# A vision tower with a mixture of experts: who adds the down-projected pairs of the last two images, and where they are stored from

### What does this kernel compute?

```python
# n = rows of h (256 per image), 16 experts, h = 128, c = 256
w = softmax(masked gates)                      # (n, 16)
q, k, v = sum_e w[:, e] * (x @ proj[e])        # for q_proj, k_proj, v_proj
attn = softmax(q @ k.T / sqrt(128))
o = attn @ v                                   # (n, 128)
z = einsum('ne,nh->enh', w, o)
out = einsum('enh,ehc->nc', z, o_proj)         # sum over the 16 experts
h = h + out
```

### Which lines change?

For every fourth pair of the last two images (j = 3, 7, 11, 15) VectorE adds both experts, one after the other, and ScalarE and GpSimd skip it. Pairs 7 and 15 are the last of their tile: before them VectorE adds GpSimd's partial sum to its own, and with the last expert it writes the result. GpSimd's final add and its store are gone; the sync engine's queue stores. Image 15 has its own result buffer, its own normalised shares and its own mixed values (`late_result`, `late_share`, `late_o`), and the instructions that make the latter two stand earlier in ScalarE's and VectorE's order.

```diff
+        late_result = (result, m_xn)
+        late_share = (share_n, fallback)
+        late_o = ((mo_t_hi[:, :], mo_t_lo[:, :]), (mx_hi[:, 0, :], mx_lo[:, 0, :]))
+        LATE_TURN = EXPERTS // 2
+        def vector_alone(j):
+            return j % 4 == 3
+        def late_steps(at, pairs):
+            return ((late_steps(0, EXPERTS) if at else 0)
+                    + sum(1 + vector_alone(j) + (j % LATE_TURN == LATE_TURN - 1) for j in range(pairs)))
+        def late_terms(at, pairs):
+            return (late_terms(0, EXPERTS) if at else 0) + sum(not vector_alone(j) for j in range(pairs))
...
@@ sync engine
+            for at in range(2):
+                for t in range(TT):
+                    sp.wait_ge(late_step, late_steps(at, LATE_TURN * (t + 1)))
+                    sp.dma_start(out[LATE + at, t * P:(t + 1) * P, :], late_result[at][:, t, :])\
+                        .then_inc(late_stored, 16)
+            sp.wait_ge(late_stored, 16 * 2 * TT)
...
@@ GpSimd, late_sums
                 for j in range(DOWNS):
+                    if vector_alone(j):
+                        continue
                     e, t = late_pair(j)
+                    k = late_terms(at, j)
+                    pool.wait_ge(late_scaled, k + 1)
...
-                    if e == EXPERTS - 2:
-                        pool.wait_ge(late_step, DOWNS * at + j + 1)
-                        pool.wait_ge(late_added, DOWNS * at + j + 1)
-                        pool.wait_ge(stored, 16 * (LATE + TT * at))
-                        nc.gpsimd.tensor_tensor(result[:, t, :], parts[:, 0, t, :], parts[:, 1, t, :],
-                                                ALU.add).then_inc(late_summed, 1)
-                        pool.wait_ge(late_summed, TT * at + t + 1)
-                        pool.dma_start(out[b, t * P:(t + 1) * P, :], result[:, t, :]).then_inc(stored, 16)
...
@@ ScalarE, last_body
                 late_scale(LATE, 9, 12)
+                act.wait_ge(mixed, b + 1)
+                nc.scalar.activation(late_o[1][0], attn_bank[:, 0:ROWS], ACT.Copy).then_inc(mo_hi_done, 1)
                 late_scale(LATE, 12, DOWNS)
-                act.wait_ge(mixed, b + 1)
-                act.wait_ge(down_done, DOWNS * b)
-                nc.scalar.activation(mo_t_hi[:, :], attn_bank[:, 0:ROWS], ACT.Copy).then_inc(mo_hi_done, 1)
                 late_scale(b, 0, DOWNS)
...
@@ VectorE, late_add
+                    last_turn = e == EXPERTS - 2
+                    if last_turn:
+                        dve.wait_ge(late_step, done)
+                        dve.wait_ge(late_added, late_terms(at, j))
+                        nc.vector.tensor_tensor(before, before, parts[:, 1, t, :], ALU.add).then_inc(late_step, 1)
+                        done += 1
+                    dve.wait_ge(down_done, DOWNS * b + j + 1)
+                    for i in range(1 + vector_alone(j)):
+                        if e or i:
+                            dve.wait_ge(late_step, done)
+                        to = late_result[at][:, t, :] if last_turn and i else parts[:, 0, t, :]
+                        nc.vector.scalar_tensor_tensor(out=to, in0=late_bank[j % 4][:, i * COLS:(i + 1) * COLS],
+                                                       scalar=late_share[at][:, t, e + i:e + i + 1], in1=before,
+                                                       op0=ALU.mult, op1=ALU.add).then_inc(late_step, 1)
+                        before = parts[:, 0, t, :]
+                        done += 1
...
@@ VectorE, last_body
                 late_add(LATE, 0, 3)
                 attention_max(b)
-                late_add(LATE, 3, DOWNS)
-                split_mixed(b)
-                dve.wait_ge(late_scaled, DOWNS)
-                normalise_shares(b)
+                late_add(LATE, 3, 9)
+                normalise_shares(b, late_share[1])
+                late_add(LATE, 9, 13)
+                split_mixed(b, *late_o[1])
+                late_add(LATE, 13, DOWNS)
                 late_add(b, 0, DOWNS)
...
@@ TensorE, late_down
-                    positive(pe, late_scaled, DOWNS * at + j - 3)
+                    if at or j >= 4:
+                        gone = (at, j - 4) if j >= 4 else (0, DOWNS + j - 4)
+                        if vector_alone(j):
+                            pe.wait_ge(late_step, late_steps(gone[0], gone[1] + 1))
+                        else:
+                            pe.wait_ge(late_scaled, late_terms(gone[0], gone[1] + 1))
```

More of the change, by code:

```diff
@@ L291, in build @@
         late_term = raw[:, 1, :].rearrange("p (s c) -> p s c", s=4)
+        late_result = (result, m_xn)
+        late_share = (share_n, fallback)
+        late_o = ((mo_t_hi[:, :], mo_t_lo[:, :]), (mx_hi[:, 0, :], mx_lo[:, 0, :]))
         LATE = IMAGES - 2
+        LATE_TURN = EXPERTS // 2
         def late_pair(j):
-            return 2 * (j % (EXPERTS // 2)), j // (EXPERTS // 2)
+            return 2 * (j % LATE_TURN), j // LATE_TURN
+        def vector_alone(j):
[5 more added lines that the diff above has]
+            return (late_terms(0, EXPERTS) if at else 0) + sum(not vector_alone(j) for j in range(pairs))
         def last_images(b):
@@ L356, in build @@
         late_added = sem("late_added")
-        late_summed = sem("late_summed")
+        late_stored = sem("late_stored")
         summed = sem("summed")
@@ L1367, in late_sums @@
                 for j in range(DOWNS):
+                    if vector_alone(j):
+                        continue
                     e, t = late_pair(j)
+                    k = late_terms(at, j)
+                    pool.wait_ge(late_scaled, k + 1)
                     if e:
-                        pool.wait_ge(late_scaled, DOWNS * at + j + 1)
-                        pool.wait_ge(late_added, DOWNS * at + j)
-                        nc.gpsimd.tensor_tensor(parts[:, 1, t, :], parts[:, 1, t, :], late_term[:, j % 4, :],
+                        pool.wait_ge(late_added, k)
+                        nc.gpsimd.tensor_tensor(parts[:, 1, t, :], parts[:, 1, t, :], late_term[:, k % 4, :],
                                                 ALU.add).then_inc(late_added, 1)
                     else:
-                        pool.wait_ge(late_scaled, DOWNS * at + j + 1)
-                        nc.gpsimd.tensor_copy(parts[:, 1, t, :], late_term[:, j % 4, :]).then_inc(late_added, 1)
-                    if e == EXPERTS - 2:
-                        pool.wait_ge(late_step, DOWNS * at + j + 1)
-                        pool.wait_ge(late_added, DOWNS * at + j + 1)
-                        pool.wait_ge(stored, 16 * (LATE + TT * at))
-                        nc.gpsimd.tensor_tensor(result[:, t, :], parts[:, 0, t, :], parts[:, 1, t, :],
-                                                ALU.add).then_inc(late_summed, 1)
-                        pool.wait_ge(late_summed, TT * at + t + 1)
-                        pool.dma_start(out[b, t * P:(t + 1) * P, :], result[:, t, :]).then_inc(stored, 16)
+                        nc.gpsimd.tensor_copy(parts[:, 1, t, :], late_term[:, k % 4, :]).then_inc(late_added, 1)
             def body(b, project, front):
@@ L1401, in _ @@
             bodies(pool, body)
-            pool.wait_ge(stored, 16 * (LATE + 2 * TT))
+            pool.wait_ge(stored, 16 * LATE)
         @block.scalar
@@ L1424, in late_scale @@
                 for j in range(first, last):
+                    if vector_alone(j):
+                        continue
                     e, t = late_pair(j)
[L1426 to L1429, removed]
+                    k = late_terms(at, j)
+                    act.wait_ge(late_step, late_steps(at, j + 1))
+                    positive(act, late_added, k - 3)
+                    nc.scalar.activation(late_term[:, k % 4, :], late_bank[j % 4][:, COLS:2 * COLS], ACT.Copy,
+                                         scale=late_share[at][:, t, e + 1:e + 2]).then_inc(late_scaled, 1)
             def last_body(b):
@@ L1522, in attention_max, with normalise_shares @@
                     .then_inc(m_bias_done, 1)
-            def normalise_shares(b):
+            def normalise_shares(b, to=share_n):
                 dve.wait_ge(m_exp, b + 1)
@@ L1528, in normalise_shares, with split_mixed @@
                 dve.wait_ge(m_inv_done, b + 1)
-                nc.vector.tensor_tensor(share_n[:, :, :], share[:, 0, :, :],
+                nc.vector.tensor_tensor(to[:, :, :], share[:, 0, :, :],
                                         m_inv[:, :].unsqueeze(2).to_broadcast([P, TT, EXPERTS]),
                                         ALU.mult).then_inc(share_n_done, 1)
-            def split_mixed(b):
+            def split_mixed(b, high=mo_t_hi[:, :], low=mo_t_lo[:, :]):
                 dve.wait_ge(mo_hi_done, b + 1)
-                nc.vector.tensor_tensor(mo_t_lo[:, :], attn_bank[:, 0:ROWS], mo_t_hi[:, :].bitcast(F32),
+                nc.vector.tensor_tensor(low, attn_bank[:, 0:ROWS], high.bitcast(F32),
                                         ALU.subtract).then_inc(mo_lo_done, 1)
```

(12 more changed lines are left out.)

### What does the profiler show before the change?

One profiled execution on the slowest core, in us unless ns is written; L12 is line 12 of the kernel. 1 busy time (PEld: TensorE's weight loads), 2 busy tenths in 40 slices (PEclk: granted clock), 3 DMA queues, 4 the chain that ended last, 5 costly groups with the idle time before them and its releaser, 6 DMA issues. The chain is left out here.

```text
span 1477.5 us, 34290 instructions
## 1 busy us (share of the span) xinstructions
PE 1400.1 (95%) x11780; PEld 1302.5 (88%) x11780; DVE 1134.5 (77%) x2668; ACT 476.1 (32%) x1586; POOL 421.6 (29%) x408
## 2 busy tenths in 40 slices
PE   2799999999999999978999999999999999999995
PEld 1688898888888889978999999999999999999994
DVE  3777777777777777778888778887888788878854
ACT  2266555565555655664200110011000110011014
POOL 1555555555555555542000000000000000000007
PEclk8799999999999999998999999999999999999998
DMA  6634544555555554243100000000000000000000
GB/s 222 152 88 111 120 117 113 123 116 123 123 118 119 119 120 103 73 130 111 43 8 1 7 7 7 0 7 7 7 0 7 7 7 0 7 7 7 0 8 15
DMA packets 88749, 91.01 MB, mean 62 GB/s; under 512 B 13196, under 2 KB 83407, under 8 KB 88703
## 3 DMA queue, kind: packets, MB, share of 16 engines
q1 hardware_dynamic: 72779, 70.17, 19.4%
q10 hardware_dynamic: 13716, 13.73, 3.8%
q0 software_dynamic: 2208, 6.50, 1.5%
HBM read 39.99 MB, written 8.43 MB: 33 GB/s over the span
## 5 line engine op out<-in xcount | busy, mean ns | idle before, releaser
L1660 PE MATMUL bank<-me,mx_hi 128*128 128x384 f32 x2048 | 532.8, 341 | 0.0
L1660 PEld LDWEIGHTS bank<-me,mx_hi 128*128 128x128 f32 x2048 | 370.2, 188 | 19.5 <-DVE mx_lo L464 0.3
L1513 DVE SCALAR_TENSOR_TENSOR part<-bank,share,part 128x384 f32<-128x384 f32 x448 | 276.1, 617 | 114.7 <-PE bank L1660 101.3
L1660 PE MATMUL bank<-me,mx_lo 128*128 128x384 f32 x1024 | 345.0, 337 | 0.0
L723 POOL TENSOR_TENSOR rotated<-own_part,other_part 128x512 f32<-128x512 f32 x128 | 162.7, 1293 | 254.4 <-DVE other_part L976 164.8
L816 ACT ACTIVATE prob<-masked,neg_max 128x128 f32<-128x128 f32 x512 | 197.9, 391 | 2.1 <-DVE neg_max L990 2.1
L1660 PEld LDWEIGHTS bank<-me,mx_lo 128*128 128x128 f32 x1024 | 192.6, 188 | 0.0
L1556 DVE SCALAR_TENSOR_TENSOR out_part<-bank,share_n,out_part 128x256 f32<-128x256 f32 x392 | 169.8, 478 | 12.9 <-PE bank L1705 9.5
L1397 POOL TENSOR_TENSOR work<-out_part 128x512 f32<-128x512 f32 x14 | 18.0, 1289 | 526.0 <-DVE out_part L1556 526.0
L1176 PE MATMUL bank<-x_hi,w_hi 128*128 128x256 f32 x512 | 152.6, 298 | 2.7 <-DVE x_lo L966 1.5
L728 POOL TENSOR_TENSOR prob<-prob,inv_total 128x512 f32<-128x512 f32 x128 | 139.4, 1100 | 43.7 <-DVE inv_total L996 43.4
(11 more groups left out here) (181 smaller groups left out, 2772.8 us busy)
## 6 DMA issues: line engine op xcount, KB each, us to landing
qk<-rotated SPq DMA_DIRECT2D x512, 64.0 KB, 2.1
x_in<-in_x ACTq DMA_DIRECT2D x16, 768.0 KB, 9.5
stack<-padded SPq DMA_DIRECT2D x39, 288.0 KB
v_cross<-v SPq DMA_DIRECT2D x128, 64.0 KB, 2.0
out<-work POOLq DMA_DIRECT2D x14, 256.0 KB, 2.6
work<-in_w_moe SPq DMA_DIRECT2D x9, 384.0 KB, 4.0
padded<-gray SPq DMA_DIRECT2D x13, 258.0 KB, 2.7
raw<-in_w_moe SPq DMA_DIRECT2D x7, 384.0 KB, 3.5
```

The source lines that it names most:

```text
L1513: nc.vector.scalar_tensor_tensor(out=(qkv if e == EXPERTS - 1 else part)[:, t, :], in0=src, scalar=by, in1=part[:, t, :], op0=ALU.mult, op ...
L1660: last = nc.tensor.matmul(dst, s[:, ct, t * P:(t + 1) * P], w[:, e, ct, :], start=(n == 0), stop=(n == 3 * CT - 1))
```

### What were the times without the change?

| what | value |
|---|---|
| median of 3 runs | 1479.84 us (1479.22 to 1480.09) |
| the profiled execution, its own time | 1479.25 us |
| span of that execution in the profile | 1477.5 us |
| busy share of the span: PE / DVE / ACT / POOL | 95% / 77% / 32% / 29% |
| busy from 1465 to 1470 us: PE / DVE / ACT / POOL | 0.02 / 0.48 / 1.90 / 4.17 us of 5 |
| granted TensorE clock, mean | 0.984 |

### What was predicted before the run?

GpSimd sets the pace before; a VectorE-GpSimd hand-off replaces that limit, 7.9 against 8.2 us a turn. Last write 0.7 us earlier plus store 0.8 us gives 1.5 us less: 1478.3 us, range 1475.4 to 1479.9 us.

### Did it help?

About level: a run takes 0.19% less time than it did.

The changed kernel takes 1476.03 us (median of 18 runs, 1474.24 to 1477.90) against 1478.58 us for the kernel before (18 runs). The ratio is 0.9981 with a 95% interval of 0.9974 to 0.9988: faster by 0.19%. The profiled execution took 1477.64 us, with a span of 1475.9 us.

What follows compares the result with a forecast made beforehand.

Steps and rivals of the forecast that it cites:

- a gain of 0.7 us from VectorE's additions: Last two images: VectorE's last write at 1471.8 us, 0.7 us ahead of GpSimd's last sum.
- 0.8 us from the stores: Kernel's end: sync queue loses the 0.30 us gap before issue and lands in 2.1 instead of 2.6 us.
- about 8.2 us for a tile: After the last expert projections: GpSimd's seven adds, copy, final add and store issue cost about 8.2 us per eight pairs.
- the 2.59 us which TensorE waited for the mixed values: Between the last two images: TensorE's 2.59 us wait for split mixed values, mostly not on the path.
- 7.9 us for a tile: VectorE per eight pairs: eight multiply-adds 4.3 us, wait 2.0, sum of halves about 0.5, eighth pair's experts 1.07.
- a wait for GpSimd before the eighth pair: Each tile's end: ScalarE's 0.48 us and three queued 0.85 us GpSimd adds, less VectorE's 1.07 us: 2.0 us.
- its way to 1481.7 us: Strongest opposite case: GpSimd one add further behind at four waits, adding 3.4 us; chance of slower 0.06.
- the gap before the issue: Last store: the 0.30 us gap before its issue disappears on the sync queue.
- an earlier landing: Last store: on the sync queue it lands in 2.1 us instead of 2.6 us.

### Why was the prediction right in its outcome and wrong in a term?

The main cause of the measured gain is the move of the stores from GpSimd's queue to the sync engine's, with the wait for them. In the traces, counted from the first transposes of the last body, it is worth 5.6 us. About half of that (2.85 us) is time in GpSimd's order, and the rest (2.73 us) is a shorter ending. Image 15's own buffers with the early split (its mixed values made and split into two parts while image 14 is still being multiplied) are by themselves worth nothing (0.06 us), and VectorE's additions give 2.2 us back. The sum is the 3.3 us between the two traces, of which the timed runs confirm 2.6 us (1478.58 to 1476.03 us, ratio 0.9981, 0.9974 to 0.9988).

| kernel | last result of an engine, us | end, us | ratio to before |
|---|---|---|---|
| before | 35.98 | 40.99 | 1 |
| before, only the stores moved | 33.13 | 35.41 | 0.9970 (0.9957 to 0.9982) |
| the same, with own buffers and early split | 33.19 | 35.47 | 0.9966 (0.9955 to 0.9978) |
| changed: VectorE's additions too | 35.55 | 37.68 | 0.9981 (0.9974 to 0.9988) |
| changed, stores back on GpSimd's queue | 35.21 | 40.39 | 1.0002 (0.9993 to 1.0011) |

The ratios of the second, third and fourth row overlap in their intervals. That the changed kernel is slower than the two above it rests on the traces; the timed runs agree in direction: 7 of the 13 runs of those two are faster than the fastest of the changed kernel's 18 (1474.24 us), though they were not all taken in one session.

The prediction held 1478.3 us the likeliest, 1475.4 to 1479.9 us its range, and a change within 0.2% the likeliest outcome. Measured were 1476.03 us, 0.6 us inside the lower end, and 0.19%, at the edge of that outcome. The distance of 2.3 us from the likeliest value is in part the base: the 1479.84 us that it started from were the median of three runs, and 18 runs gave 1478.58 us. The rest is the sum, 1.5 us less by forecast and 2.55 us less by measurement. That the sum came as near is in part luck: it expected a gain of 0.7 us from VectorE's additions, which cost 2.2 us, and 0.8 us from the stores, which brought 5.6 us.

Point by point:

- The prediction had GpSimd set the pace before, with about 8.2 us for a tile (128 rows of an image, eight pairs of experts). Right: 8.30 us between two tiles. It was also right that the 2.59 us which TensorE waited for the mixed values were off the path. With the stores moved, adding the early split to the kernel changed the last sum by 0.06 us.
- It had VectorE need 7.9 us for a tile, of which 2.0 us are a wait for GpSimd before the eighth pair. Right: 7.98 us, with waits of 2.00, 1.81, 2.01 and 1.60 us; that GpSimd might fall a further addition behind at each of them, its way to 1481.7 us, did not come. With the wait and the sum of the partial sums left out (and so GpSimd's share left out of the output), a tile took 5.55 us and the kernel 1466.51 us. With VectorE's lone pairs put at the seventh and eighth place instead of the fourth and eighth, the same work took 7.45 us a tile and the kernel 1472.54 us against 1476.03 us. So the price of VectorE's share is the hand-off, not the number of its operations.
- It put VectorE's last write 0.7 us ahead of GpSimd's last sum. Nearly: 0.43 us. The clock took a part: in the last tile TensorE ran at half speed for about 3.5 us, and the tile took 8.30 us, where it took 7.96 us at full clock in the kernel with the stores put back. So some 0.3 us of the 2.2 us that the additions cost in the trace are the clock of that one execution.
- It gave the store's new queue 0.8 us: 0.30 us for the gap before the issue and 0.5 us for an earlier landing. This is the step that failed, a term of the sum that was mis-sized: it measured 2.88 us between the two traces. The gap gave 0.25 us and the landing 0.3 us (2.0 to 1.7 us; the 2.6 and 2.1 us of the prediction were read from stores of 256 KB and copies of 64 KB, and these stores have 128 KB). The other 2.3 us come behind the landing, a stretch that the prediction left out. Before, the last store was issued at 1472.78 us, landed about 2.0 us later, and the span went on for 2.7 us more; after, the store issued at 1473.81 us landed 1.7 us later and the span ended 0.4 us after that.
- What filled most of the 2.7 us is the DRAIN, the instruction that closes GpSimd's program. It started at 1475.0 us, when GpSimd had seen its store land, and took 2.35 us. In the changed kernel it started at 1471.6 us, took 2.64 us and ended 1.3 us before the store landed. With the stores moved and GpSimd working as near to the end as before, it ran beside the store too, and the span ended 2.28 us after GpSimd's last sum instead of 5.01 us.
- The same step had a second hole. The three earlier stores stood in GpSimd's order, 0.9 us each with their gap, and GpSimd was the limit. Moving the stores alone took a tile from 8.30 to 7.38 us. I had these 0.9 us in my 8.2 us for GpSimd, and credited them to VectorE's additions. Against 7.38 us, VectorE's 7.98 us is a loss. That is why 7.9 against 8.2 us was right and the reading of it, that the additions bring 0.7 us, was wrong.
- The early split was not idle in the changed kernel. With VectorE as the limit, putting the mixed values back into the shared buffers made TensorE idle for 3.54 us, a stretch at half clock followed, and the kernel took 1478.60 us, 3 us more in the trace. That the 2.59 us were mostly not on the path, as the prediction put it, holds while GpSimd sets the pace.

The Trainium skill, "Advanced Engine Details and Errata", section "DGE: Hardware vs Software", gives about 1 us to the first byte for a transfer issued by GpSimd and about 0.6 us for one issued by the sync engine. The traces come near and have both a little longer: the last store's first bytes moved about 1.1 us after its issue before and about 0.8 us after. That is 0.3 us of the 2.88 us; the larger part is what follows the landing.

Open: whether the queue that issues the last store matters for the ending, or only the engine that waits for it. In every kernel here one engine did both, so a store issued by GpSimd and waited for by another engine was not measured. What the DRAIN does in its 2.35 us is not shown either.

### What carries over to other kernels?

Price an instruction that an engine issues, a store above all, as part of that engine's order; where the engine is the limit, its removal alone may be worth more than the work that one moves off it. Measure the end of a kernel from the last result to the end of the span, not only to the landing of the store, and look at what the engine that waits for the last store still has to do behind it. When a chain is split over two engines, place the pair that only one of them handles where the other one's queue has to catch up, and compare the new limit with the old one after the free improvements, not before.

### What did the runs show of the hardware that was not expected?

The DRAIN that closes an engine's program took GpSimd 2.35 us in the two kernels in which GpSimd waited for the last store, and 2.64 us in the six others, where it started while the last addition still ran. In the kernel before it took VectorE 0.52 us, ScalarE 0.49 us and the sync engine 0.14 us.

The last store of 128 KB cost 5.01 and 5.18 us from the last result to the end of the span when GpSimd issued it and waited for it, and 2.11 to 2.28 us when the sync engine did, in five kernels. In the run without the hand-off it was 3.05 us, also from the sync engine, because GpSimd's DRAIN ended 1.0 us after the landing.

The granted clock fell in one profile and not in another with the same order of TensorE's work. In the changed kernel TensorE had stood idle for 1.86 us before 1465.53 us, and for 1.18 us eight microseconds earlier; the clock then stood at 0.50, the lower of the two levels (1.2 GHz), until about 1469 us. In the kernel with the stores back on GpSimd's queue the idle times were 1.87 and 1.17 us, and the clock stayed at 1.00. The windows are, first for the changed kernel and then for that one (busy us of PE, PEld, DVE, ACT and POOL, granted clock, DMA share, GB/s):

```profile
1465.00:1467.00 2.00, 1.47 (x4) 1.19 (x5) 1.79 (x4) 0.95 (x2) 0.40 (x1) 0.67 0.19 66
1467.00:1469.00 2.00, 2.00 (x7) 1.51 (x6) 1.49 (x4) 0.58 (x2) 1.46 (x2) 0.50 0.01 4
```

```profile
1462.00:1463.00 1.00, 0.68 (x3) 0.48 (x3) 0.90 (x3) 0.31 (x1) 0.43 (x1) 1.00 0.00 0
1463.00:1465.00 2.00, 2.00 (x10) 1.47 (x9) 1.70 (x4) 1.12 (x3) 1.53 (x4) 1.00 0.19 70
```
